# Keys and values projected in the Mamba chunks and carried to attention through DRAM

## The chip, the cores and the metric

The kernel runs on one core of a Trainium2 chip. The metric is the device time of one launch in microseconds. The core has five engines, each with its own queue of instructions: PE (TensorE, matmuls; its weight loads are shown as PEld), DVE (VectorE), ACT (ScalarE), POOL (GpSimd) and SP (SyncE, which here only issues DMAs). They meet at semaphores. An engine takes its instructions strictly in the order in which they are written, so an instruction that waits holds up all that stand behind it.

## What is computed

A decoder layer over x (16 batches, 256 tokens, 128 channels) and a context of 16 x 1601 x 64:

```python
# Mamba (S6) with two batches side by side: 64 inner channels, 32 states
y = layernorm(x); left, right = split(y @ W_up + b_up)
left = s6(silu(causal_dwconv(left)))            # 256 steps of h = dA*h + dB
x = layernorm(2*x + (left * silu(right)) @ W_down + b_down)
# cross attention, 16 heads of 8 channels
q, k, v = x @ Wq + bq, ctx @ Wk + bk, ctx @ Wv + bv
x = layernorm(x + softmax(q k^T / sqrt(8)) v @ Wo + bo)
# top-1 of 8 experts (128 -> 1024 -> 512 -> 128), residual and layernorm
```

The projections of keys and values, `ctx @ Wk` and `ctx @ Wv`, depend on inputs alone. They are what the change moves.

## The kernel before

The kernel has three stages, one behind the other, each a block in which all five engines run their own programs.

**Mamba** (`mamba_stage`). Eight pairs of batches. A pair has 8 chunks of 4 states, numbered c. For each chunk PE spreads the rows of B and C over the partitions (`spread`, into the banks ps_b and ps_c), ACT copies them out (`copy_b`, `copy_c`, b_sb and c_sb) and makes the decays (`exp_da`, four exponentials into dA), POOL makes dB (`delta_u_b`), DVE runs the recurrence as one scan of 1024 columns (L854, h) and multiplies h by C into hC for even chunks (L863), POOL for odd ones (L386), and PE sums hC over the states (`n_sum`, ps_y). Between these lie the pieces of the next pair (normalise, up projection, convolution, silu, delta) and of the last (`skip`, `apply_gate`, `down`, residual, layer norm). The order is written out by hand: `pair` in each engine's program says what stands in which chunk. The bank ps_bc holds the projection of B and C of the next pair and is used only in chunks 4 and 5.

At the start SP issues 21 loads of Mamba's inputs, 12 of its weights, three small ones, the eight of the experts' w1 (0.5 MB each) and then the zeros for x_slots (32 of 0.5 MB) (L296 to L340). Its queue runs in that order.

**Attention** (`attention_stage`). A loop over the 16 batches. Its unit of time is the step, 4 groups of heads times 13 tiles of keys, 52 in an iteration, written as 26 pairs of steps. In a pair of steps PE makes four score products (L1433, ps_s), of which ACT takes the exponential (L1521), 4 to 6 units for the next group's row maxima (L1390, ps_m), which DVE reduces (L1570), and the products of two earlier steps with V (L1402, ps_o). Everything else that PE does for a batch is a "round" through one bank, ps_x. The table `ROUNDS` says at which step each round stands; `bank_round` fills the bank and `drain` on ACT or DVE empties it; a round waits until the one before it is drained. For the next batch these are: four rounds "ctx" (transposes of the context, split in two fp32r parts), "x" and "q", four "k" and four "v". `units_at` deals out the 128 units of an iteration over the steps so that all have about equal cost by `ROUND_COST`.

On POOL, `split_keys` splits the context in two parts, `split` does it for keys and queries (kq into parts), `spread_q` and `spread_v` make qblk and V, and `copy_x` copies two tiles of x to xs for the round "x". SP loads the context of the batch after the next (`load_keys`), fills the stack from parts (`fill_stack`) and moves the row of maxima (`fill_row`).

**Experts** (`experts_stage`): 39 tiles of rows that the attention loop has scattered to x_slots.

## Time and profile before

| | us |
|---|---|
| median of three runs | 2293.04 |
| lowest and highest | 2285.30, 2293.76 |
| the profiled execution, its own time | 2285.05 |
| its span in the profile | 2280.9 |
| Mamba stage, about | 0 to 517 |
| opening of the attention stage, about | 517 to 574 |
| attention loop, 16 iterations, about | 574 to 2047 |
| experts, about | 2047 to 2281 |

The span runs from the first to the last instruction; the profiled execution's own time is 4 us longer, and lies at the low end of the three runs. In the views an engine's idle time is put down to what released it. Matmuls are pipelined, so that the records of neighbouring ones overlap: the time between two starts says more than the length of one.

### The profile page before, as it was taken

How to read it: one execution, taken by the hardware profiler on the slowest of the kernel's cores; microseconds unless marked ns; L12 is line 12 of the kernel's file. 1: busy time of each engine (PE TensorE's matmuls, PEld its weight loads, DVE VectorE, ACT ScalarE, POOL GpSimd, SP SyncE). 2: the span in 40 equal slices, each digit the busy share in tenths (PEclk: the TensorE clock that was granted, in tenths of full speed). 3: DMA queues.
4: the chain of work that ended last, by engine and by line, in shares of the span. 5: the costliest groups of instructions: out<-in, count | busy, mean ns of one | idle time of the engine just before them, and what ended most of it. 6: DMA issues, size and time to landing. Idle time of an engine off the chain costs nothing. (4 is left out here: it accounts for less than half of the span.)

```text
span 2280.9 us, 49691 instructions
## 1 busy us (share of the span) xinstructions
PE 1988.5 (87%) x13882; PEld 1375.4 (60%) x13883; DVE 1799.8 (79%) x3954; ACT 1347.5 (59%) x2667; POOL 877.0 (38%) x1324
## 2 busy tenths in 40 slices
PE   3566656665999999999999999999999999995997
PEld 2454545453666666666666666666666666663665
DVE  6999999987787777877877878778777787774554
ACT  3554444441666666666666666666666666662554
POOL 3555555564143244333432433334323343341222
PEclk8878787775999999999999999999999999995999
DMA  6400000003111121110211121202111112122100
GB/s 232 182 1 0 0 0 1 0 0 72 22 40 41 26 53 32 35 38 22 53 32 35 40 45 31 42 22 53 32 35 38 37 38 43 24 53 51 28 26 21
DMA packets 67877, 89.74 MB, mean 39 GB/s; under 512 B 41279, under 2 KB 54092, under 8 KB 67838
## 3 DMA queue, kind: packets, MB, share of 16 engines
q1 hardware_dynamic: 65502, 84.93, 15.6%
q0 software_dynamic: 2336, 4.35, 0.6%
q8 instruction: 17, 0.28, 0.1%
q14 instruction: 22, 0.18, 0.0%
HBM read 19.16 MB, written 21.71 MB: 18 GB/s over the span
## 5 line engine op out<-in xcount | busy, mean ns | idle before, releaser
L1570 DVE TENSOR_REDUCE mx<-ps_m 128x1 f32<-128x400 f32 (+1 forms) x2093 | 1076.2, 566 | 320.0 <-PE ps_m L1390 317.9
L1521 ACT ACTIVATE pT<-ps_s 128x512 f32<-128x512 f32 (+1 forms) x1664 | 862.0, 601 | 339.2 <-PE ps_s L1433 301.0
L1390 PE MATMUL ps_m<-stack,qblk 96*128 96x400 f32 (+1 forms) x2093 | 766.0, 375 | 12.8 <-DVE mx L1570 5.1
L1433 PE MATMUL ps_s<-qblk,stack 97*128 97x512 f32 (+1 forms) x1664 | 687.8, 413 | 12.5 <-ACT pT L1521 12.4
L1390 PEld LDWEIGHTS ps_m<-stack,qblk 96*128 96x128 f32 x2093 | 395.5, 191 | 210.6 <-DVE mx L1570 160.4
L1402 PE MATMUL ps_o<-pT,V 128*32 128x256 f32 (+1 forms) x6672 | 447.1, 385 | 0.0
L1433 PEld LDWEIGHTS ps_s<-qblk,stack 97*128 97x128 f32 (+1 forms) x1664 | 308.7, 186 | 128.5 <-ACT pT L1521 70.6
L1262 POOL TENSOR_TENSOR qblk<-stack,own 96x1024 fp32r<-96x1024 f32 x68 | 128.8, 1894 | 429.4 <-DMA stack<-parts 224.5
L1402 PEld LDWEIGHTS ps_o<-pT,V 128*32 128x32 f32 (+1 forms) x6672 | 174.3, 109 | 153.5 <-ACT pT L1521 52.4
L1255 POOL TENSOR_TENSOR parts<-kq,unit_col 128x1601 fp32r<-128x1601 f32 (+1 forms) x32 | 55.4, 1731 | 392.1 <-ACT kq L1473 390.9
L376 POOL TENSOR_TENSOR dB<-du,b_sb 128x1024 f32<-128x1024 f32 x56 | 172.7, 3084 | 74.0 <-ACT b_sb L574 65.8
L1272 POOL TENSOR_TENSOR V<-vn,bv 128x32 f32<-128x32 f32 (+1 forms) x884 | 188.1, 250 | 10.6 <-POOL qblk L1262 7.4
L447 PE MATMUL ps_y<-hC,ident 128*128 128x256 f32 x512 | 166.0, 486 | 10.6 <-DVE y L776 5.5
L854 DVE TENSOR_TENSOR_SCAN h<-dA,dB 128x1024 f32<-128x1024 f32 x64 | 172.0, 2688 | 0.8 <-ACT dA L581 0.7
L447 PEld LDWEIGHTS ps_y<-hC,ident 128*128 128x128 f32 x512 | 124.0, 251 | 38.4 <-DVE y L776 7.1
L386 POOL TENSOR_TENSOR hC<-h,c_sb 128x1024 f32<-128x1024 f32 x32 | 85.5, 2673 | 145.4 <-DVE h L854 83.0
L440 PE MATMUL ps_c<-bc,pick 128*128 128x256 f32 x256 | 52.3, 333 | 88.7 <-DVE hC L863 78.4
L581 ACT ACTIVATE dA<-delta,a_neg 128x255 f32<-128x255 f32 x256 | 108.5, 498 | 21.8 <-DVE h L854 16.2
L1809 POOL DMA_INDIRECT out_dram<-out_rows,idt x39 | 38.3, 983 | 167.6 <-DVE out_rows L2026 159.7
L440 PEld LDWEIGHTS ps_c<-bc,pick 128*128 128x128 f32 x256 | 41.2, 224 | 98.7 <-DVE hC L863 87.0
L574 ACT ACTIVATE b_sb<-ps_b 128x1024 f32<-128x1024 f32 x64 | 64.9, 1014 | 48.6 <-PE ps_b L440 48.6
L157 POOL DMA_INDIRECT x_slots<-xsc,slot x34 | 34.1, 1002 | 113.6 <-DVE slot L145 102.3
(312 smaller groups left out, 2191.4 us busy)
## 6 DMA issues: line engine op xcount, KB each, us to landing
stack<-parts SPq DMA_DIRECT2D x136, 232.1 KB, 3.4
x_slots<-zero SPq DMA_DIRECT2D x32, 516.0 KB, 15.6
stack<-parts SPq DMA_DIRECT2D x68, 200.1 KB, 2.7
keys<-in_ctx_dram SPq DMA_DIRECT2D x18, 384.0 KB
w<-in_L_ffn_w_dram SPq DMA_DIRECT2D x8, 512.0 KB, 7.3
xt<-x_slots SPq DMA_DIRECT2D x40, 64.5 KB, 1.8
stack<-parts SPq DMA_DIRECT2D x68, 32.0 KB, 2.3
w<-in_L_ffn_w_dram SPq DMA_DIRECT2D x8, 256.0 KB, 4.6
```

Of the source, the lines that this page charges most:

```text
L376: pool.tensor_tensor(out=dB[:, c % 2, :, :], in0=du[:, :].unsqueeze(1).to_broadcast([P, CH, L]), in1=b_sb[:, c % 2, :, :], op=ALU.mult).th ...
L440: last = pe.matmul(ps[:, n, :], pick[:, c * CH + n, :], bc[:, par, s, :], start=True, stop=True)
L447: last = pe.matmul(ps_y[:, 0:L], ident[:, :], hC[:, hc_buf(c), n, :], start=(c == 0 and n == 0), stop=(c == NCH - 1 and n == CH - 1))
L581: last = act.activation(dA[:, c % 2, n, 1:], delta[:, 1:], ACT.Exp, scale=a_neg[:, k:k + 1])
L854: dve.tensor_tensor_scan(flat(h[:, c % 2, :, :]), flat(dA[:, c % 2, :, :]), flat(dB[:, c % 2, :, :]), 0.0, ALU.mult, ALU.add).then_inc(S[" ...
L1262: pool.tensor_tensor(out=qblk[0:SR, g, :, :], in0=stack[0:SR, g, LK:].bitcast(F32).unsqueeze(1).to_broadcast([SR, HG, L]), in1=own[:, :, : ...
L1272: pool.tensor_tensor(out=V[0:p, t, heads, 0:DK], in0=vn[0:p, t, cols].rearrange("p (h d) -> p h d", d=DK), in1=b_v[0:p], op=ALU.add).then_ ...
L1390: pe.matmul(ps_m[:, m_buf(w), 0:cols], qblk[0:SR, g, head, P * tile:P * tile + P], stack[0:SR, g, k0:k0 + cols], start=True, stop=True).th ...
L1402: last = pe.matmul(ps_o[32 * h:32 * h + 32, g % 2, :], V[0:r, kt, HG * g + h, :], pT[0:r, s % (2 * PAIRED), h, :], start=(kt == 0), stop=( ...
L1433: pe.matmul(ps_s[0:r, half % 3, :, :], stack[0:SR + 1, g, P * kt:P * kt + r], qblk[0:SR + 1, g, 2 * i:2 * i + 2, :], start=True, stop=True ...
L1521: act.activation(pT[0:r, step % (2 * PAIRED), 2 * i:2 * i + 2, :], ps_s[0:r, half % 3, :, :], ACT.Exp, scale=DK ** -0.5).then_inc(S["exps" ...
L1570: dve.reduce_max(mx[:, par, u // 4, quarter:quarter + 1], ps_m[:, m_buf(w), 0:QUARTER[quarter][1]], AX.X).then_inc(S["reduced"], 1)
```

## The change

In the Mamba stage, new SBUF tensors hold the context of two batches (keys), its transpose (ctxT, even tiles in partitions 0 to 63, odd ones in 64 to 127) and two copies each of Wk and Wv; the outputs k_sb and v_sb lie in pick0, which is not used once it has been copied. A batch's projection is ten rounds through ps_bc: two of transposes, four for keys, four for values, now in fp32 matmuls over 64 rows in place of fp32r over 128. A pair has 20 rounds. `KV_AT` gives their number by chunk: 3, 3, 3, 3, 0, 3, 3, 2. PE fills (`kv_round`), ACT drains (`kv_drain`), and each round waits until the one before is drained. SP writes keys and values of each batch to DRAM and loads the context of later ones. ACT waits for the new weights ahead of its first copy of y.

In the attention stage the twelve rounds "ctx", "k" and "v" are gone from both tables, with the context's loads and splits. SP loads keys straight to kq and values to vn, for the batch after the next and for the next one. `copy_x` for the next round "x" stands at the end of the iteration before. The units are dealt out anew by the same rule.

```diff
+    KV = [("ctx", 0), ("ctx", 1)] + [("k", i) for i in range(4)] + [("v", i) for i in range(4)]
+    KV_AT = {0: 3, 1: 3, 2: 3, 3: 3, 5: 3, 6: 3, 7: 2}
+    KV_EARLY = 12
@@ Mamba, SP
             for e in range(E):
                 sp.dma_start(pre.w1[:, e, :].bitcast(F32), a["L0_ffn_w1"][e]).then_inc(pre.sems["weights_in"], 16)
+            for half in range(2):
+                rows = slice(DC * half, DC * half + DC)
+                sp.dma_start(wk2[rows, :], a["L0_xattn_Wk"]).then_inc(S["kvw_in"], 16)
+                sp.dma_start(wv2[rows, :], a["L0_xattn_Wv"]).then_inc(S["kvw_in"], 16)
+            sp.dma_start(bk[:, :], col(a["L0_xattn_bk"])).then_inc(S["kvw_in"], 16)
...
+            load_keys(0)
+            load_keys(1)
...
+            for n in range(NB):
+                base = len(KV) * n
+                if n + 2 < NB:
+                    sp.wait_ge(S["kv_full"], base + 2)
+                    load_keys(n + 2)
+                sp.wait_ge(S["kv_free"], base + 6)
+                sp.dma_start(pre.k_dram[n, :, :], k_sb[:, :, :].rearrange("p t c -> p (t c)")[:, 0:LK]).then_inc(S["k_out"], 16)
+                sp.wait_ge(S["kv_free"], base + 10)
+                sp.dma_start(pre.v_dram[n, :, :], v_sb[:, :, :].rearrange("p t c -> p (t c)")).then_inc(S["v_out"], 16)
@@ Mamba, PE
+            def kv_round(j, r):
+                kind, i = KV[r % len(KV)]
+                par = r // len(KV)
+                if not (isinstance(j, int) and j == 0 and r == 0):
+                    pe.wait_ge(S["kv_free"], j * KV_PAIR + r)
+                if kind == "ctx":
+                    if i == 0:
+                        pe.wait_ge(keys_in[par], j * 32 + 32)
+                    for n, t in enumerate(range(8 * i, min(8 * i + 8, KT), 2)):
+                        two = min(2, KT - t)
+                        last = pe.transpose(ps_bc[0:DC * two, P * n:P * n + P], keys[:, par, t:t + two, :].rearrange("p t d -> p (t d)"),
+                                            ident[:, :])
+                elif kind == "k":
+                    half, k0, tiles = k_tiles(i)
+                    rows = slice(DC * half, DC * half + DC)
+                    last = pe.matmul(ps_bc[:, 0:P * len(tiles)], wk2[rows, :], ctxT[rows, k0:k0 + P * len(tiles)], start=True, stop=True)
+                else:
...
+                    for n, t in enumerate(tiles):
+                        last = pe.matmul(ps_bc[:, P * n:P * n + P], ctxT[rows, P * (t // 2):P * (t // 2) + P], wv2[rows, :],
+                                         start=True, stop=True)
+                last.then_inc(S["kv_full"], 1)
@@ Mamba, ACT
+            def kv_drain(j, r):
...
+                if i == 0 and kind != "ctx" and not (isinstance(n, int) and n == 0):
+                    act.wait_ge(S["k_out" if kind == "k" else "v_out"], n * 16)
+                act.wait_ge(S["kv_full"], j * KV_PAIR + r + 1)
...
+            act.wait_ge(S["kvw_in"], 16 * 5)
             y_copy(0)
@@ attention
-ROUNDS = {2: ("norm", 3), 4: ("concat", 0), 5: ("out", 0), 6: ("x", 0), 7: ("q", 0), 8: ("ctx", 0), 9: ("max", 1),
-          10: ("ctx", 1), 11: ("ctx", 2), 12: ("ctx", 3), 14: ("k", 0), 15: ("k", 1), 16: ("norm", 0), 17: ("k", 2),
...
+ROUNDS = {2: ("norm", 3), 4: ("concat", 0), 5: ("out", 0), 6: ("x", 0), 7: ("q", 0), 9: ("max", 1), 16: ("norm", 0),
...
@@ attention, SP
+            load_k(0)
+            load_v(0)
             sp.dma_start(pre.br[:, :], row(a["L0_ffn_router_b"]).to_broadcast([P, E])).then_inc(pre.sems["br_in"], 16)
-            sp.wait_ge(S["keys2_ready"], 4)
-            load_keys(1)
             sp.wait_ge(S["parts_ready"], 4)
+            load_k(1)
             for g in range(G4):
                 fill_stack(0, g)
...
             with nc.Fori(0, NB, engines=[mybir.EngineType.SP], hint_back_edge=True) as b:
                 fill_row_at = lambda k: fill_row(round_of(b, "max", k), k % G4)
+                sp.wait_ge(S["v_ready"], b * (4 * KT) + 4 * KT)
+                load_v((b + 1) % NB)
                 fill_row_at(1)
-                sp.wait_ge(S["keys2_ready"], b * 4 + 8)
-                load_keys((b + 2) % NB)
+                sp.wait_ge(S["parts_ready"], b * 4 + 8)
+                sp.wait_ge(S["scores"], b * HALVES + 2 * KT)
+                fill_stack(b + 1, 0)
+                load_k((b + 2) % NB)
                 fill_row_at(2)
```

How instructions move, at three places. First SP in the opening of Mamba, where the loads of w1 are followed by the zeros; before:

```order
L332 DMA wr<-in_L_ffn_router_w_dram 128x8
L333 DMA b_raw<-in_L_ffn_b_dram 128x64
L334 DMA b_raw<-in_L_ffn_b_dram 128x8
L336 DMA w<-in_L_ffn_w_dram 128x1024 x8
L340 DMA x_slots<-zero 128x1032 [waits m_zero_ready]
```

And now (wk and wv are Wk and Wv, m_bk is the keys' bias):

```order
L364 DMA w<-in_L_ffn_w_dram 128x1024 x8
L367 DMA wk<-in_L_xattn_Wk_dram 64x128
L368 DMA wv<-in_L_xattn_Wv_dram 64x128
L367 DMA wk<-in_L_xattn_Wk_dram 64x128
L368 DMA wv<-in_L_xattn_Wv_dram 64x128
L369 DMA m_bk<-in_L_xattn_bk_dram 128x1
L374 DMA keys<-in_ctx_dram 128x12x64 [waits m_keys_padded]
```

The five small loads, for which ACT waits, stand behind the eight of w1.

Second, PE in a pair's first three chunks (the first pair); before:

```order
L440 MATMUL ps_b<-bc,pick 128x256 x8
L440 MATMUL ps_c<-bc,pick 128x256 x4
L440 MATMUL ps_b<-bc,pick 128x256 x4
L440 MATMUL ps_c<-bc,pick 128x256 x4
L447 MATMUL ps_y<-hC,ident 128x256 x4
L440 MATMUL ps_b<-bc,pick 128x256 x4
L440 MATMUL ps_c<-bc,pick 128x256 x4
```

And now, chunk 1 and the head of chunk 2:

```order
L495 MATMUL ps_b<-bc,pick 128x256 x4
L530 MATMUL ps_bc<-ctxT,wk 128x512
L495 MATMUL ps_c<-bc,pick 128x256 x4
L530 MATMUL ps_bc<-ctxT,wk 128x384
L502 MATMUL ps_y<-hC,ident 128x256 x4
L530 MATMUL ps_bc<-ctxT,wk 128x256
L495 MATMUL ps_b<-bc,pick 128x256 x4
L535 MATMUL ps_bc<-wv,ctxT 128x128 x4
L495 MATMUL ps_c<-bc,pick 128x256 x4
```

A round stands between the two spreads, one behind the second, and one behind the sum.

Third, ACT in the same two chunks; before:

```order
L574 ACTIVATE b_sb<-ps_b 128x1024 [waits m_db0_done,m_b_ps]
L581 ACTIVATE dA<-delta,a_neg 128x255 [waits m_scanned]
L581 ACTIVATE dA<-delta,a_neg 128x255 x3
L588 ACTIVATE c_sb<-ps_c 128x1024 [waits m_c_ps]
L554 ACTIVATE s_r<-d_r 128x256 [waits m_r_steps]
L538 ACTIVATE e_c<-n_c 128x256 [waits m_silu_steps]
L540 ACTIVATE l_c<-e_c,one_col 128x256 [waits m_c_exp]
L574 ACTIVATE b_sb<-ps_b 128x1024 [waits m_db_done,m_b_ps]
```

And now (the drains write to pick, in which keys and values lie):

```order
L666 ACTIVATE b_sb<-ps_b 128x1024 [waits m_db0_done,m_b_ps]
L703 ACTIVATE pick<-ps_bc,m_bk 128x4x128 [waits m_kv_full]
L673 ACTIVATE dA<-delta,a_neg 128x255 [waits m_scanned]
L673 ACTIVATE dA<-delta,a_neg 128x255 x3
L680 ACTIVATE c_sb<-ps_c 128x1024 [waits m_c_ps]
L703 ACTIVATE pick<-ps_bc,m_bk 128x3x128 [waits m_kv_full]
L646 ACTIVATE s_r<-d_r 128x256 [waits m_r_steps]
L630 ACTIVATE e_c<-n_c 128x256 [waits m_silu_steps]
L632 ACTIVATE l_c<-e_c,one_col 128x256 [waits m_c_exp]
L703 ACTIVATE pick<-ps_bc,m_bk 128x2x128 [waits m_kv_full]
L666 ACTIVATE b_sb<-ps_b 128x1024 [waits m_db_done,m_b_ps]
L707 ACTIVATE pick<-ps_bc 128x4x128 [waits m_kv_full]
```

The last drain of chunk 1 now stands behind s_r, which waits for DVE, and ahead of the next copy of b.

## Rows read from the trace of the kernel before

**Rows 1.** The page, busy tenths in 40 slices of the span.

```profile
PE   3566656665999999999999999999999999995997
DVE  6999999987787777877877878778777787774554
```

**Rows 2.** Busy time in three stretches: Mamba under the zeros, one pair, one iteration.

```profile
core 0: us, PE busy (x) PEld busy (x) DVE busy (x) ACT busy (x) POOL busy (x), PEclk, DMA share, GB/s
46.00:60.00 14.00, 6.36 (x24) 5.27 (x24) 13.79 (x9) 8.15 (x18) 8.23 (x3) 0.66 1.03 405
...
283.00:343.00 60.00, 35.19 (x157) 27.66 (x158) 59.93 (x68) 29.02 (x56) 32.86 (x11) 0.86 0.00 0
...
1127.70:1219.80 92.10, 90.80 (x728) 61.35 (x728) 72.17 (x178) 62.44 (x126) 33.64 (x69) 1.00 0.18 37
```

**Rows 3.** The copies of q; then PE's groups of rounds in one iteration, busy and mean.

```profile
L1475 ACT ACTIVATE kq<-ps_x,bq x16: 476/477/478, 589.2 to 1970.3; 128x256 f32<-128x256 f32 x16
...
L1363 PE MATMUL ps_x<-w_kv,ctxT 128*128 128x128 f32 (+1 forms) x26 | 3.3, 265 | 0.0
L1356 PE MATMUL ps_x<-ctxT,w_kv 128*128 128x512 f32 (+1 forms) x8 | 2.3, 368 | 0.0
L1333 PE MATMUL ps_x<-ident,keys 128*128 128x128 f32 (+1 forms) x13 | 2.0, 268 | 0.0
```

**Rows 4.** PE in order of time (start, length): two pairs of steps in the loop.

```profile
1166.33 0.40 PE L1433 MATMUL ps_s<-qblk,stack 97*128 97x512 f32 x1
...
1168.01 1.01 PE L1363 MATMUL ps_x<-w_kv,ctxT 128*128 128x128 f32 x8
1168.95 1.07 PE L1402 MATMUL ps_o<-pT,V 128*32 128x256 f32 x16
...
1171.27 0.45 PE L1433 MATMUL ps_s<-qblk,stack 97*128 97x512 f32 x1
...
1174.62 0.40 PE L1433 MATMUL ps_s<-qblk,stack 97*128 97x512 f32 x1
```

**Rows 5.** The start: ACT, SP and DVE in time, and the landing of L336.

```profile
24.75 0.60 ACT L526 ACTIVATE yT<-ps_t 128x512 f32<-128x512 f32 x1 [0.47 <-PE ps_t L416]
...
L336 SPq DMA_DIRECT2D w<-in_L_ffn_w_dram x8: 432/442/711, 28.0 to 31.6; - x8
...
DMA to landing us min/median/max: 3.6/7.3/10.7
...
46.17 2.29 DVE L854 TENSOR_TENSOR_SCAN h<-dA,dB 128x1024 f32<-128x1024 f32 x1 [0.17 <-ACT dA L581]
```

**Rows 6.** DVE in order of time, one pair of Mamba.

```profile
283.01 2.28 DVE L854 TENSOR_TENSOR_SCAN h<-dA,dB 128x1024 f32<-128x1024 f32 x1
...
296.37 2.28 DVE L854 TENSOR_TENSOR_SCAN h<-dA,dB 128x1024 f32<-128x1024 f32 x1
...
298.88 1.21 DVE L863 TENSOR_TENSOR hC<-h,ps_c 128x1024 f32<-128x1024 f32 x1
...
302.90 2.27 DVE L854 TENSOR_TENSOR_SCAN h<-dA,dB 128x1024 f32<-128x1024 f32 x1
...
307.76 4.43 DVE L854 TENSOR_TENSOR_SCAN h<-dA,dB 128x1024 f32<-128x1024 f32 x1
...
340.46 2.58 DVE L708 SCALAR_TENSOR_TENSOR n_r<-right 128x256 f32<-128x256 f32 x1
342.97 2.28 DVE L854 TENSOR_TENSOR_SCAN h<-dA,dB 128x1024 f32<-128x1024 f32 x1
```

**Rows 7.** ACT and PE in order of time, chunks 1 to 3 of that pair.

```profile
296.48 0.42 ACT L554 ACTIVATE s_r<-d_r 128x256 f32<-128x256 f32 x1 [5.35 <-DVE d_r L712]
...
290.75 3.78 PE L447 MATMUL ps_y<-hC,ident 128*128 128x256 f32 x8 [0.76 <-DVE y L776]
...
294.88 0.63 PE L440 MATMUL ps_c<-bc,pick 128*128 128x256 f32 x4
...
300.72 1.89 PE L447 MATMUL ps_y<-hC,ident 128*128 128x256 f32 x8
```

More of the change, by code:

```diff
@@ L179, in mamba_stage, with kv_rounds, k_tiles @@
     SUMS_AT = {1: (0,), 3: (2,), 4: (1,), 5: (4,), 6: (3,), 7: (6, 5)}
+    KV = [("ctx", 0), ("ctx", 1)] + [("k", i) for i in range(4)] + [("v", i) for i in range(4)]
+    KV_PAIR = 2 * len(KV)
+    KV_AT = {0: 3, 1: 3, 2: 3, 3: 3, 5: 3, 6: 3, 7: 2}
+    KV_EARLY = 12
+    assert sum(KV_AT.values()) == KV_PAIR
+    def kv_rounds(c):
+        n = sum(v for k, v in KV_AT.items() if k < c)
+        return list(range(n, n + KV_AT.get(c, 0)))
+    def k_tiles(i):
+        half, first = i % 2, 4 * (i // 2)
+        return half, P * first, list(range(2 * first + half, min(2 * first + half + 8, KT), 2))
     def hc_buf(c):
@@ L481, in pair @@
                         n_sum(j - 1, NCH - 1)
+                    if c > 4 and left_over:
+                        pe.wait_ge(S["bc_ready"], j + 2)
+                    for r in todo[0:1]:
+                        kv_round(j, r)
                     if c % 2:
@@ L502, in pair @@
                         down(j - 1)
+                    for r in todo[1:] if c == NCH - 1 else todo[2:]:
+                        kv_round(j, r)
             in_turn(pe, PAIRS, pair)
@@ L616, in pair @@
                     if c < NCH - 1:
-                        prepare(j, c + 1, not (first and c == 0))
+                        copy_b(j, c + 1, not (first and c == 0))
+                        for r in todo[0:1]:
+                            kv_drain(j, r)
+                        exp_da(j, c + 1, not (first and c == 0))
+                        todo = todo[1:]
                     if c == NCH - 1:
@@ L1327, in bank_round @@
                     pe.wait_ge(S["bank_free"], rounds - 2)
[L1328 to L1334 removed]
+                if kind == "x":
                     pe.wait_ge(S["xs_ready"], 1 if b is None else b * 2 + 2)
```

168 lines of the change are left out of this document (82 added, 86 removed).

## The prediction

> **What bounds the kernel now.** I read the page first, then the stretches, then for each stage the engines in order of time. The page shows two bounds, one after the other: in the first nine of the 40 slices DVE stands at 9 and PE at 5 or 6, from slice 11 on PE stands at 9 and DVE at 7 or 8 [rows 1]. In the Mamba stage a pair of batches takes 60.0 us, from the scan at 283.01 to the one at 342.97 [rows 6], and DVE is busy for 59.93 of them, PE for 35.19, ACT for 29.02 [rows 2]. In the attention loop one iteration takes (1970.3 - 589.2) / 15 = 92.07 us, by the copies of q, one in each [rows 3], and PE is busy for 90.80 of 92.10 us, DVE for 72.17 and ACT for 62.44 [rows 2]. What the change takes from the loop it takes from its bound; what it puts into Mamba it puts on two engines that are not the bound there. The experts' stage and the attention stage's opening are all but untouched.
>
> **What leaves the loop.** Each iteration loses 13 transposes of the context (L1333), 8 matmuls for keys (L1356) and 26 for values (L1363). Their groups are busy for 2.0 + 2.3 + 3.3 = 7.6 us of PE in one iteration [rows 3]. Count times mean would give 13.3 us, which is too much: a matmul's record holds its way through the pipeline. The start of the next group tells more: eight matmuls for values begin at 1168.01 and the next group at 1168.95, so one costs 0.118 us and 26 cost 3.1 us [rows 4], against 3.3 by the union. The same step is seen whole in [rows 4]: the pair of steps from 1166.33 to 1171.27, with two rounds for values and six units, takes 4.94 us, the next one, with a round "max" and five units, 3.35 us. Of the 1.59 us a unit is some 0.2. I take 7.3 us an iteration, between 6.5 (0.118 us for each of 34 matmuls and 13 transposes is 5.5, and 1 us for the eight round ends) and 8. The units are dealt out anew, but there are still 128 of them. Sixteen iterations give **-117 us** (-104 to -128).
> Is PE still the bound at 84.8 us? DVE needs 72.2 of them, ACT 62.4 less twelve copies of up to 0.6 us, some 56 [rows 2]. Both fit. The new waits in the loop are SP's: it waits until POOL has spread V (the end of `spread_v`, early in the iteration) before it loads the next values, and behind that wait stands the row of maxima for g = 1, wanted only after step 9; the load of keys stands behind the first fill of the stack. Each is 0.82 or 0.85 MB; the zeros of Mamba moved at 405 GB/s [rows 2], so a load is 2.1 us, and its user comes many steps later. The x that is copied an iteration early only takes 0.6 us of POOL to another place, and POOL is busy for 33.64 of 92.1 us [rows 2]. Zero for both. The split of the keys begins after the round for q instead of after that for keys and so has more slack than before.
>
> **The attention stage's opening.** DVE's memsets set its start, and DVE loses only two short instructions (the split of the weights, L1542 and L1544) ahead of the split of the keys; but the load of the second batch's keys now stands ahead of the first fill of the stack in SP's queue, 2.1 us. Together I take **+1 us** (-2 to +3).
>
> **What Mamba's start pays.** ACT's first copy of y (L526) ran at 24.75 us, after 0.47 us of waiting for PE [rows 5]. In the change ACT waits there for five small loads (Wk and Wv twice, bk), which SP issues behind the eight loads of w1. Those were issued from 28.0 to 31.6 us, and landed 3.6 to 10.7 us after their issue, the last near 42.3 if it is the one that took longest [rows 5]. Five more issues of some 0.6 us end near 35.3. On a queue that keeps its order they land at about 42.6, and all that follows the copy moves by 42.6 - 24.8 = 17.8 us: the first scan, at 46.17 now [rows 5], comes at 64. DVE has nothing else to do meanwhile. If small loads overtook the large ones they would land about 2 us after 35.3, and it would be 12.5. I take **+18**.
> The Trainium skill, DMA: Bandwidth & Descriptors, section "Queues, rings and completion order", says that one engine takes the descriptors of a ring in order, and that a semaphore's increment lands after that engine's earlier writes. By that it is 18, without it 12.5 and a forecast lower by 5 us; the landing times of w1 that grow from 3.6 to 10.7 us agree with it.
>
> **What each pair pays.** A pair gets 20 rounds, all through one bank, ps_bc: PE fills it, ACT drains it, and the next round waits for the drain. Prices: four fp32 matmuls of 256 columns (eight records) took 1.89 us at the high clock and 3.78 at the low one [rows 7], so a round of 512 columns costs PE about 0.9 or 1.85 us; the transposes less. ACT drains 512 columns in 0.60 us, as the copy of y [rows 5]; 22 drains, some shorter, are 12 us. So ACT goes from 29 to 41 of 60 us and PE from 35 to 48 at the high clock. Neither fills up, but the order matters. A chunk with three rounds reads: PE spreads b (0.6), round, spreads c (0.6), round, sum (1.8), round; ACT copies b (1.0), drain, four exponentials (1.7), in odd chunks copies c (1.0), drain, drain. Followed hand over hand at the high clock an odd chunk comes to 7.0 us and an even one to 6.2. DVE's scans begin at 283.01, 296.37 (two chunks on), 302.90 and 307.76 [rows 6]: 24.8 us for chunks 0 to 3, against 26 by the walk, and 35 us for the other four, against 24. Only the early chunks are too short.
> The place where it shows: ACT's sigmoid s_r waits for DVE's d_r and runs at 296.48 [rows 7]. The third round of chunk 1 is drained after it and the logarithm, near 298.3. Only then may PE start the first round of chunk 2, and only after that spread c, which now runs at 294.88 [rows 7] and would run at 299.4. DVE's product hC at 298.88 [rows 6] waits for it until 300.1. Behind it PE has another round ahead of `down`, so the residual after hC moves by 1.8 us, and the scans at 302.90 and 307.76 by about 2. Chunk 4 is 13 us long and has no round, and takes in the rest. So +2 at the high clock throughout. PE's granted clock is 0.86 on average now [rows 2], and falls after stretches in which PE had nothing to do; the rounds fill most of these, so I expect it higher, not 1.0. With some rounds at the low clock I take **+3.5** for each of six pairs in the middle, bounds 1 and 9. The first pair has shorter chunks: +4. In the last pair nothing of a next pair lies between DVE's scans, so the walk of 6.2 to 7.0 us shows in every chunk: +8. Its last round stands ahead of the last sum and `down`: +1.5. Sum: 21 + 4 + 8 + 1.5 = **+34.5** (8 to 75).
> The DMAs of this stage lie beside: the outputs of keys and values are 27 MB over 450 us, behind zeros that end near 87 us, and the first drain that waits for one comes at about 104 us.
>
> **Sum.** 2285.05 (span 2280.9) - 117 + 1 + 18 + 34.5 = 2221.6 us. The median of the three runs is 8 us above the profiled one, the lowest beside it; I put the forecast at **2224**.
>
> **The rivals.**
> 1. *Rounds hidden.* DVE's time in Mamba is partly waiting for POOL: n_r took 2.58 us for 256 columns, hC 1.21 for 1024 [rows 6]. If delays of ACT only shift POOL's products to places where DVE would have stood anyway, the pairs cost nothing: 2285 - 117 + 1 + 18 = 2187. For: several rows of a pair are as long as n_r. Against: hC waits on PE and ACT, not on POOL. Chance 0.13.
> The Trainium skill, SBUF — State Buffer, section "SBUF: two separate sides", says that DVE and GpSimd hold a shared port for whole instructions, one against the other; ACT and PE don't take part. By that rule added work of PE and ACT costs DVE nothing through the port, which would leave 2187; the row of n_r agrees with the lock, and no row yet shows what ps_bc costs.
> 2. *Mamba becomes PE's* (slower than before). At the low clock a chunk with three rounds comes to 10.8 us by the same walk, 60% over its time now. The place is chunks 1 to 3 and 5 to 7, PE's sum and rounds one behind another. If most of the stage runs so, a pair takes 76 us: 2285 - 117 + 1 + 18 + 8 x 16 = 2315. It decides from 12.3 us a pair on: then nothing is won. Against: the clock stood at 1.00 where PE was dense [rows 2]. Chance 0.10.
> 3. *The loop gives back half.* DVE or the hand-over of ps_s and ps_m sets the pair of steps (DVE is idle 20 us in an iteration, but unevenly: the layer norm's steps lie where the rounds of the context were, and these were its cover). Then only 3.6 us leave an iteration: 2285 - 58 + 53 = 2280. Against: the pair from 1171.27 took 3.35 us with five units [rows 4], 0.5 more than DVE's five reductions of 0.57. Chance 0.12.
> 4. *The change doesn't wait at the start*, because the five loads land early: 2204 to 2209. Chance 0.05.
>
> **How the numbers follow.** Forecast 0.60 (2195 to 2255), rival 1 0.13, 2 0.10, 3 0.12, 4 0.05. The range leaves out rival 2, the upper end of rival 3 and the forecast's own tails: 2178 to 2276. About 0.5% (11.5 us) is what a measurement of this kernel can tell from no change. Faster by more: forecast, 1, 4 and half of 3, 0.84. Within: the other half of 3, 0.06. Slower: rival 2, 0.10.
>
> **What would show it.** Right: DVE's first scan near 64 us with ACT idle ahead of the first copy of y; scans 63 to 64 us apart from pair to pair; DVE idle before hC of chunk 2, released by PE's spread c; iterations of 84 to 86 us with PE above 95% busy. Wrong: the copy of y before 40 us; pairs of 60 us or of over 70; a granted clock below 0.8 in Mamba; iterations of over 88 us, or DVE waiting less for PE in the loop than PE for DVE; or PE waiting for the stack's fill behind the new loads.

## The result, and the profile after

The changed kernel takes 2419.71 us (median of four runs, 2408.06 to 2423.51), the kernel before on the same chip 2289.17 us. The ratio is 1.0565, with a 95% interval of 1.0544 to 1.0586: slower by 5.6%, where 2224 us and "faster" were forecast. The profiled execution took 2423.51 us, its span is 2421.7 us. The two profiled spans differ by 140.8 us, and the terms of the prediction's own sum take that up, each measured between the same two instructions in both traces:

| stretch | before, us | after, us | difference | forecast |
|---|---|---|---|---|
| start to the first scan of Mamba | 46.2 | 63.8 | +17.7 | +18 |
| first to last scan | 456.7 | 516.7 | +60.0 | +33 |
| last scan to the attention stage's first instructions | 14.3 | 21.0 | +6.7 | +1.5 |
| these to the first score | 56.5 | 58.3 | +1.9 | +1 |
| first to last score (the loop) | 1473.0 | 1527.5 | +54.5 | -117 |
| sum | | | +140.8 | -63.5 |

So 171 of the 204 us between forecast and measurement lie in the loop, and 32 in the Mamba stage. First the page, as in [rows 1], now with PE's granted clock in tenths of full speed (full is 2.4 GHz, the low level of 1.2 GHz is half of it):

```profile
PE   2888898887599999999989999998999899995997
DVE  3888777865788888788788888888788887885454
PEclk9778887877599999999999999999999999996999
```

PE is no longer at 9 in every slice of the loop, and DVE is there at 8 more often than at 7. The windows of one middle pair of Mamba and of one iteration answer to [rows 2], and the third is a part of that iteration:

```profile
core 0: us, PE busy (x) PEld busy (x) DVE busy (x) ACT busy (x) POOL busy (x), PEclk, DMA share, GB/s
330.40:398.60 68.20, 57.65 (x239) 39.83 (x238) 55.05 (x67) 39.24 (x78) 30.86 (x12) 0.80 0.17 61
1233.60:1329.30 95.70, 88.68 (x682) 57.27 (x681) 77.98 (x178) 56.94 (x114) 29.70 (x65) 0.95 0.20 49
1251.00:1262.00 11.00, 7.45 (x39) 4.44 (x41) 8.57 (x17) 3.76 (x9) 4.43 (x4) 0.69 0.01 3
```

The iteration has grown from 92.1 to 95.5 us, although it has fewer instructions: 682 matmul records on PE against 728, with 178 on DVE in both. PE is idle for 7 us of it instead of 1.3. DVE has as many as before, and yet 5.8 us more of busy time. Three kinds of instruction hold 4.9 us of them, by their groups over the 17 executions. In the changed kernel:

```profile
L1702 DVE TENSOR_TENSOR a_mom<-a_st 128x2 f32<-128x2 f32 x17 | 47.0, 2767 | 0.0
L114 DVE TENSOR_TENSOR low<-lg,best 128x16 f32<-128x16 f32 x17 | 24.0, 1410 | 0.0
L1717 DVE TENSOR_TENSOR a_rr<-a_rr,a_ve 128x2 f32<-128x2 f32 x17 | 19.6, 1153 | 0.0
```

and the same three in the kernel before (L1626 is the layer norm's first step on its statistics, L112 the router's comparison, L1641 a step of the reciprocal root):

```profile
L112 DVE TENSOR_TENSOR low<-lg,best 128x16 f32<-128x16 f32 x17 | 2.8, 163 | 0.0
L1641 DVE TENSOR_TENSOR a_rr<-a_rr,a_ve 128x2 f32<-128x2 f32 x17 | 2.6, 151 | 0.0
L1626 DVE TENSOR_TENSOR a_mom<-a_st 128x2 f32<-128x2 f32 x17 | 2.5, 145 | 0.0
```

A step on two elements per partition takes 2.77 us instead of 0.145. In order of time around it (start and length in us; POOL, then DVE, then PE):

```profile
1248.20 3.54 POOL L1363 TENSOR_TENSOR parts<-kq,unit_col 128x1601 fp32r<-128x1601 f32 x2 [5.90 <-ACT kq L1559]
1251.82 3.85 POOL L1366 TENSOR_TENSOR parts<-kq,parts 128x1601 fp32r<-128x1601 f32 x2
```

```profile
1248.38 0.49 DVE L1700 BATCH_NORM_STATS2 a_st<-xb 128x6 f32<-128x128 f32 x2
...
1251.74 0.27 DVE L1659 CAST negT<-ps_x 8x128 fp32r<-8x128 f32 x1
1251.94 2.93 DVE L1702 TENSOR_TENSOR a_mom<-a_st 128x2 f32<-128x2 f32 x1
1254.80 0.14 DVE L1703 TENSOR_TENSOR a_mom<-a_st 128x2 f32<-128x2 f32 x1
...
1255.74 2.01 DVE L1646 TENSOR_REDUCE mx<-ps_m 128x1 f32<-128x400 f32 x4
```

```profile
1249.76 1.07 PE L1494 MATMUL ps_o<-pT,V 128*32 128x256 f32 x16
...
1256.36 0.70 PE L1482 MATMUL ps_m<-stack,qblk 96*128 96x400 f32 x1 [3.55 <-DVE mx L1646]
1256.99 1.94 PE L1494 MATMUL ps_o<-pT,V 128*32 128x256 f32 x16
```

DVE's step begins 0.12 us after POOL's second half of `split`. That half is two instructions, and the step ends with the first of them, at 1254.87 and 1254.86 us:

```profile
1251.82 3.05 POOL L1366 TENSOR_TENSOR parts<-kq,parts 128x1601 fp32r<-128x1601 f32 x1
```

In all 16 iterations of the loop the two ends lie within 0.02 us of each other: the step is held while POOL's instruction runs. Not every DVE step is. The reductions from PSUM keep their 0.57 us under POOL's instructions, and the layer norm's statistics (L1700), which read one tensor in SBUF, kept their 0.3 us in all 32 cases in which they ran wholly under `split`. Behind the held step stand the reductions that free PE's banks, so PE stands still for 3.55 us, and after that runs at its low clock: sixteen records take 1.94 us where they took 1.07 ahead of the gap, and the clock's mean is 0.69 over the 11 us of the third window. In the loop of the changed kernel the clock falls to its low level 31 times, each time behind a gap of 1.3 to 3.6 us on PE; before the change it stays at the high level from 578 us to the end of the loop. There `split` ran 20 us behind that step, while DVE did little but reductions from PSUM:

```profile
1146.30 0.14 DVE L1626 TENSOR_TENSOR a_mom<-a_st 128x2 f32<-128x2 f32 x1
```

```profile
1165.79 3.54 POOL L1255 TENSOR_TENSOR parts<-kq,unit_col 128x1601 fp32r<-128x1601 f32 x2 [23.36 <-ACT kq L1473]
1169.40 3.83 POOL L1258 TENSOR_TENSOR parts<-kq,parts 128x1601 fp32r<-128x1601 f32 x2
```

### The profile page after: what moved, and what is told of

It is laid out like the page before. It is cut to its first block and busy times, and to the rows that moved or that the text cites. A ratio compares the mean times of both kernels' runs of the same rounds, so it can differ in the third digit from the quotient of the medians.

```text
span 2421.7 us, 49188 instructions
## 1 busy us (share of the span) xinstructions
PE 2112.6 (87%) x13739; PEld 1390.9 (57%) x13740; DVE 1841.9 (76%) x3952; ACT 1334.9 (55%) x2639; POOL 800.6 (33%) x1258
## 3 DMA queue, kind: packets, MB, share of 16 engines
q1 hardware_dynamic: 71890, 140.10, 20.7%
## 5 line engine op out<-in xcount | busy, mean ns | idle before, releaser
L1482 PE MATMUL ps_m<-stack,qblk 96*128 96x400 f32 (+1 forms) x2093 | 804.3, 389 | 131.5 <-DVE mx L1646 104.9
L1482 PEld LDWEIGHTS ps_m<-stack,qblk 96*128 96x128 f32 x2093 | 411.7, 197 | 385.8 <-DVE mx L1646 308.1
L1494 PE MATMUL ps_o<-pT,V 128*32 128x256 f32 (+1 forms) x6672 | 480.5, 409 | 0.0
L1525 PEld LDWEIGHTS ps_s<-qblk,stack 97*128 97x128 f32 (+1 forms) x1664 | 316.9, 190 | 79.2 <-ACT pT L1600 16.2
L431 POOL TENSOR_TENSOR dB<-du,b_sb 128x1024 f32<-128x1024 f32 x56 | 150.8, 2692 | 160.7 <-ACT b_sb L666 152.5
L1380 POOL TENSOR_TENSOR V<-vn,bv 128x32 f32<-128x32 f32 (+1 forms) x884 | 187.9, 250 | 10.6 <-POOL qblk L1370 6.4
L982 DVE TENSOR_TENSOR_SCAN h<-dA,dB 128x1024 f32<-128x1024 f32 x64 | 164.1, 2563 | 20.2 <-ACT dA L673 20.2
L441 POOL TENSOR_TENSOR hC<-h,c_sb 128x1024 f32<-128x1024 f32 x32 | 96.9, 3027 | 153.3 <-ACT c_sb L680 137.8
L530 PE MATMUL ps_bc<-ctxT,wk 64*128 64x512 f32 (+2 forms) x128 | 87.3, 772 | 53.5 <-DVE bc L865 40.2
L703 ACT ACTIVATE pick<-ps_bc,m_bk 128x512 f32<-128x512 f32 (+1 forms) x64 | 38.6, 604 | 98.6 <-PE ps_bc L530 98.1
L535 PE MATMUL ps_bc<-wv,ctxT 64*128 64x128 f32 x416 | 75.7, 327 | 3.1 <-ACT pick L707 1.4
```

Of the source, the lines that this page charges most:

```text
L431: pool.tensor_tensor(out=dB[:, c % 2, :, :], in0=du[:, :].unsqueeze(1).to_broadcast([P, CH, L]), in1=b_sb[:, c % 2, :, :], op=ALU.mult).th ...
L441: pool.tensor_tensor(out=hC[:, hc_buf(c), :, :], in0=h[:, 1, :, :], in1=c_sb[:, :, :], op=ALU.mult).then_inc(S["hc_odd"], 1)
L982: dve.tensor_tensor_scan(flat(h[:, c % 2, :, :]), flat(dA[:, c % 2, :, :]), flat(dB[:, c % 2, :, :]), 0.0, ALU.mult, ALU.add).then_inc(S[" ...
L1380: pool.tensor_tensor(out=V[0:p, t, heads, 0:DK], in0=vn[0:p, t, cols].rearrange("p (h d) -> p h d", d=DK), in1=b_v[0:p], op=ALU.add).then_ ...
L1482: pe.matmul(ps_m[:, m_buf(w), 0:cols], qblk[0:SR, g, head, P * tile:P * tile + P], stack[0:SR, g, k0:k0 + cols], start=True, stop=True).th ...
L1494: last = pe.matmul(ps_o[32 * h:32 * h + 32, g % 2, :], V[0:r, kt, HG * g + h, :], pT[0:r, s % (2 * PAIRED), h, :], start=(kt == 0), stop=( ...
```

## Experiments

**Pairs of steps.** An iteration has 26 pairs of steps, numbered 0 to 25 here. The median lengths by place, in us, changed in this way (e1, e5 and e6 are the next three kernels):

| pair | before | after | e1 | e5 | e6 |
|---|---|---|---|---|---|
| 5 | 4.67 | 8.27 | 3.68 | 3.68 | 3.68 |
| 8 | 4.63 | 5.34 | 3.93 | 3.93 | 3.93 |
| 12 to 14 | 10.6 | 9.5 | 20.7 | 9.5 | 9.5 |
| 21 | 3.73 | 6.82 | 5.26 | 5.31 | 3.87 |
| iteration | 92.1 | 95.5 | 99.4 | 88.1 to 89.6 | 86.65 |

Three places are too long: pair 5 (L1702), pair 8 (L1717, under POOL's spread for the first group) and pair 21 (L114, under the spread for the third). A spread is POOL's product that makes qblk for one group.

**e1_split_late**: `split` kept away from the layer norm's steps.

```diff
                 pool.wait_ge(S["bank_free"], round_of(b, "q", 0))
+                pool.wait_ge(S["scores"], b * HALVES + 2 * 20)
                 split(b * 4 + 4)
```

> The changed kernel with one wait more: POOL starts the split of keys and queries (L1363, L1366) only when the scores of step 20 are done, about where it ran before the change. Theory A (POOL's split now meets DVE's small layer-norm steps with two SBUF inputs, which stand behind it; PE starves and its clock falls): the pairs of steps of 8.3 us and 5.3 us go back to about 3.2 and 3.8, the one of 6.8 us near step 42 stays, so an iteration takes 87 to 88 us instead of 95.5 and the span 2290 to 2300 us. Rival (the new loads of keys and values, or the stack's fill behind them, hold the loop up): no change, 95 us an iteration and 2420 us.

Measured: 2477.42 us, slower still. Pairs 5 and 8 did what was expected (the spread for the first group comes behind the split and moved with it), but pairs 12 to 14 took 20.7 us together instead of 9.5. The group of the scores names what they wait for, the transfer of the row of maxima:

```profile
L1526 PE MATMUL ps_s<-qblk,stack 97*128 97x512 f32 (+1 forms) x1664 | 706.3, 424 | 113.2 <-DMA qblk<-negT 105.1 <-ACT pT L1601 8.0
```

SP issues its work in the order of its program, and `fill_row_at(2)` stands there behind the wait for the split (`parts_ready`). It went out at 1297.61 us, and the scores of the third group began at 1303.46, after 5.39 us of waiting. The total missed; it says nothing against the cause, which the next two kernels test without that by-effect.

**e5_row_first** and **e6_both_apart**: both keep e1's wait. e5 sends the row ahead of SP's wait for the split; e6 also holds the third spread until the comparison is done.

```diff
                 fill_row_at(1)
+                fill_row_at(2)
                 sp.wait_ge(S["parts_ready"], b * 4 + 8)
...
                 load_k((b + 2) % NB)
-                fill_row_at(2)
```

```diff
                     pool.wait_ge(S["scores"], b * HALVES + 2 * KT * (g + 1))
+                    if g == 2:
+                        pool.wait_ge(pre.sems["routed"], b * ROUTE + 3)
                     spread_q(g, b * 4 + g + 5)
```

> POOL's split of k and q is held until ten pairs of steps of the iteration are done, as in e1_split_late, and SP now sends the row of the third group ahead of its wait for that split, which e1 left behind it. e1 took the long DVE steps away (pairs of steps 5 and 8 fell from 8.27 and 5.34 us to 3.68 and 3.93) and gave 7 to 10 us per iteration back at pairs 12 to 14, where the scores of the third group waited for that row. Theory C (DVE's small steps of the layer norm with two SBUF inputs wait for POOL's split, the reductions behind them come late, PE stands still and then runs at its low clock): both gains stay and the loss goes, iteration 95.5 - 4.6 - 1.4 = 89.5 us, time 2420 - 16 x 6.0 = 2324 us, mean of the step a_mom<-a_st 0.15 us instead of 2.77. Rival (the split is late for whatever place it has, since the stack's transfers and spreads behind it then come too late): pairs 12 to 14 or later ones stay long, time 2400 to 2480 us.

> e5 and one more wait: POOL starts its spread of q for the third group only when DVE has done the third routing step, so that it can't meet the comparison low<-lg,best (1.41 us on average in the changed kernel, 0.16 in the kernel before, where it ended at 1203.60 us and the spread began at 1203.64). Theory C: pair of steps 21 falls from 6.8 us to the 3.7 of before, 3.1 x 16 = 50 us less than e5, 2324 - 50 = 2274 us. Rival (PE's idle time there has another cause, the low clock or the logits): pair 21 stays near 6.8 us and the time at e5's.

Measured: e5 2309.28 us, e6 2279.39 us; against the kernel before 1.0104 (1.0068 to 1.0141) and 0.9959 (0.9946 to 0.9971). Moving POOL's work in time alone, and one row of SP's with it, takes 140 us from the changed kernel, 138 of them in the loop. The same three groups in e6:

```profile
L114 DVE TENSOR_TENSOR low<-lg,best 128x16 f32<-128x16 f32 x17 | 2.8, 167 | 0.0
L1720 DVE TENSOR_TENSOR a_rr<-a_rr,a_ve 128x2 f32<-128x2 f32 x17 | 2.6, 152 | 0.0
...
L1705 DVE TENSOR_TENSOR a_mom<-a_st 128x2 f32<-128x2 f32 x17 | 2.4, 144 | 0.0
```

and one iteration of it, to be laid beside the one above:

```profile
1256.60:1343.30 86.70, 85.21 (x688) 55.70 (x684) 71.76 (x179) 56.94 (x114) 29.71 (x66) 1.00 0.22 54
```

DVE's busy time is back from 77.98 to 71.76 us and the clock is at 1.00 again. The cause of the loop's loss is settled by this. The kernel before had escaped the third place by a hair: its comparison ended at 1203.60 us, and POOL's spread began at 1203.64.

```profile
1203.44 0.16 DVE L112 TENSOR_TENSOR low<-lg,best 128x16 f32<-128x16 f32 x1
```

```profile
1203.64 1.94 POOL L1262 TENSOR_TENSOR qblk<-stack,own 96x1024 fp32r<-96x1024 f32 x1 [11.88 <-PE ps_s L1433]
```

**e13_one_input**: which steps are held? The router's comparison is done as two, each with one tensor and one number per partition.

```diff
-        return dve.tensor_tensor(out=pre.low[:, :, :], in0=pre.lg[:, :, :], in1=pre.best[:, :].unsqueeze(2).to_broadcast([P, 2, E]), op=ALU.is_lt)
+        dve.tensor_scalar(pre.low[:, 0, :], pre.lg[:, 0, :], pre.best[:, 0:1], None, ALU.is_lt)
+        return dve.tensor_scalar(pre.low[:, 1, :], pre.lg[:, 1, :], pre.best[:, 1:2], None, ALU.is_lt)
```

> The changed kernel with one DVE step in another form: the comparison low<-lg,best, a tensor with a broadcast second tensor from SBUF (1.41 us on average, since it meets POOL's spread of q), becomes two comparisons with a scalar per partition, which read one tensor each. Everything else, the step place<-low,num right behind it included, still reads two. Theory (only a DVE step with two tensors from SBUF is held by POOL's running instruction): low takes under 0.2 us each and the wait moves to the next such step, place (0.28 us on average so far), which takes 1 us or more; iteration and time unchanged, 2415 to 2425 us. Rival (any DVE step that touches SBUF is held): low keeps 1.2 us or more in its first half and place stays at 0.28.

Measured: 2419.81 us (one run). The times are those of the rival:

```profile
L114 DVE TENSOR_SCALAR low<-lg,best 128x8 f32<-128x8 f32 x17 | 24.0, 1411 | 0.0
L1707 DVE TENSOR_SCALAR a_mean<-a_mom 128x2 f32<-128x2 f32 x17 | 10.4, 611 | 0.6
L115 DVE TENSOR_SCALAR low<-lg,best 128x8 f32<-128x8 f32 x17 | 5.4, 320 | 0.0
L117 DVE SCALAR_TENSOR_TENSOR place<-low,num 128x16 f32<-128x16 f32 x17 | 4.0, 236 | 0.6
```

A step that reads one tensor is held just as long (1.411 us against 1.410), and in the changed kernel too a_mean, also of one tensor, takes 0.61 us instead of 0.17. "Two tensors" is too narrow a condition. But the rival's wording, any DVE step that touches SBUF, is too wide: the layer norm's statistics read SBUF under `split` and were not held. The router's maximum (`best`), a reduction, took 0.159 us in both kernels, but no row has it under POOL's instruction. The Trainium skill, SBUF — State Buffer, section "Who interferes with whom", counts tensor_scalar among the instructions that can take both of DVE's ports and then contend with GpSimd; the rows of e13 agree, with 1.411 us.

**The Mamba stage.** Two changes of the rounds, apart and together, and the stage without them. e3 rounds the context and the weights once and multiplies in a single pass (fp32r), so that part of the precision is left out; e10 puts all rounds of chunks 2 and 5 at the chunk's end, PE's and ACT's alike (`at_end` is true there); e8 does both; e7 leaves the rounds and their drains out, and keys and values are then not computed. The first diff is from e3, the second from e10.

```diff
-        ctxT = sb("ctxT", [P, -(-KT // 2) * P])
+        ctxT = sb("ctxT", [P, -(-KT // 2) * P], F32R)
...
-                    last = pe.matmul(ps_bc[:, 0:P * len(tiles)], wk2[rows, :], ctxT[rows, k0:k0 + P * len(tiles)], start=True, stop=True)
+                    last = pe.matmul(ps_bc[:, 0:P * len(tiles)], wk3[rows, :], ctxT[rows, k0:k0 + P * len(tiles)], start=True, stop=True)
...
+            act.activation(wk3[:, :], wk2[:, :], ACT.Copy).then_inc(S["kvw_r"], 1)
```

```diff
-                    for r in todo[0:1]:
+                    for r in [] if at_end else todo[0:1]:
                         kv_round(j, r)
...
-                    for r in todo[1:] if c == NCH - 1 else todo[2:]:
+                    for r in todo if at_end else todo[1:] if c == NCH - 1 else todo[2:]:
                         kv_round(j, r)
```

> The changed kernel with the matmuls for keys and values in fp32r, with no low part: the context's transpose and both weights are rounded to fp32r, which leaves out part of the precision; rounds, drains and their order stay. Theory B (PE's own time in the rounds, at the low clock after it waited for bc, lengthens chunks 5 to 7 and 2): pairs take 60 to 62 us, the last scan comes near 530, span 2370 us. Rival (the order hand over hand, each round waiting for ACT's drain, is what costs): pairs stay at 65 us or more, span 2400 us or more.

> e3_fp32r (single-pass multiplication of keys and values, middle pairs 64.9 us, 2389 us) with all rounds of chunks 2 and 5 at the chunk's end, behind the down projection and the sums. In e3 what is left over the kernel before is chunk 2 alone (10.8 us against 6.5): PE stood 2.8 us before its first value round, waiting for ACT's drain of the last key round, which ACT reached only after DVE's d_r; ps_c, the down projection and DVE behind it came late. Theory E (PE stands behind ACT's queue, not PE's time): chunk 2 falls by 3 to 4 us, middle pairs to 61 to 62 us, time 2389 - 7 x 3.5 = 2365 us. Rival (the rounds' time on PE at its low clock is what counts, wherever they stand): chunk 2's loss moves to chunk 3 and 4, pairs stay at 65 us, time 2385 to 2400 us.

> The changed kernel with nothing but e8's placing: all rounds of chunks 2 and 5 at the chunk's end, the multiplication as in the changed kernel (full precision). Theory E (order: PE stood behind ACT's drains, and the row of work at low clock that began in chunk 5 made chunk 7 and 0 late): chunks 2 and 7 both lose most of their excess (2.3 and 4.2 us), middle pairs 62 to 64 us, time 2420 - 7 x 5 = 2385 us. Rival (PE's time at its low clock fills the chunks, so that only the cheaper multiplication of e3 helps): middle pairs stay at 66 us or more, time 2400 us or more.

> Leaves out all key and value rounds and their drains in the Mamba chunks (the stores to DRAM and the key loads stay, and keys and values are not computed); the attention loop is the changed kernel's. Theory: the rounds alone make the Mamba stage longer, so the middle pairs return from 68.3 us to 60.0, first to last scan from 516.7 us to 456.6, and the tail behind the last scan from 21.0 to 14.3: 2420 - 60 - 7 = 2353 us. Rival (the transfers, key loads and stores in the Mamba stage cost part of it): middle pairs stay over 61.5 us and the time over 2370 us.

Measured, with one middle pair of each and the distances of its scans from chunk to chunk, all in us:

| kernel | time, us | middle pair | chunks 0, 2, 3, 5, 6, 7 |
|---|---|---|---|
| before | 2289.17 | 60.0 | 7.6, 6.5, 4.9, 8.9, 7.3, 5.8 |
| after | 2419.71 | 68.2 | 10.6, 8.7, 4.9, 6.9, 9.9, 10.0 |
| e7, no rounds | 2361.03 | 60.0 | 7.6, 6.5, 4.9, 8.9, 7.3, 5.8 |
| e3, single pass | 2389.42 | 64.8 | 8.2, 10.8, 4.9, 8.9, 7.3, 5.8 |
| e10, moved | 2423.66 | 68.4 | 9.6, 9.8, 8.8, 8.9, 7.3, 5.8 |
| e8, both | 2375.40 | 61.5 | 7.6, 6.8, 7.1, 8.9, 7.3, 5.8 |

e7 shows that the rounds are the whole price of the pairs and that the transfers beside them cost nothing. Its time lies 8 us above the expected one, 6 of them in the loop, which it does not touch. e3's pairs lie between its theory and its rival, e8's are as expected, with a time 10 us above. With full precision the pairs are less regular: first to last scan took 516.7 us in the changed kernel, and 514.7, 502.7, 509.8 and 512.2 in e1, e5, e6 and e13, whose Mamba program is the same. The windows of a middle pair of e3, e10 and e8, in this order:

```profile
313.60:378.40 64.80, 50.40 (x204) 37.39 (x204) 59.62 (x67) 38.66 (x79) 31.14 (x11) 0.79 0.18 64
```

```profile
335.40:403.80 68.40, 57.75 (x241) 42.40 (x240) 56.87 (x68) 39.42 (x79) 29.95 (x11) 0.80 0.17 61
```

```profile
307.10:368.60 61.50, 46.06 (x204) 35.16 (x204) 56.71 (x67) 39.12 (x79) 30.99 (x12) 0.83 0.19 68
```

The granted clock hardly differs, 0.79 to 0.83; PE's time is what falls. In chunks 5 to 7 either cure can be enough: e3 has the lengths of before there in all its middle pairs, e10 in three of five. In chunks 2 and 3 the amount of work decides. In e3 chunk 2 was a matter of order (PE stood 2.82 us before its first round for values, behind ACT's drain), and the move is worth 3.3 us a pair. The row of that wait in e3:

```profile
328.96 1.12 PE L537 MATMUL ps_bc<-wv,ctxT 64*128 64x128 f32 x4 [2.82 <-ACT pick L705]
```

With full precision the moved rounds hold up the spread of b behind them, and through ACT and POOL the next scan; the rows are POOL's and DVE's in e10:

```profile
365.29 2.37 POOL L431 TENSOR_TENSOR dB<-du,b_sb 128x1024 f32<-128x1024 f32 x1 [9.51 <-ACT b_sb L669]
```

```profile
367.78 2.29 DVE L988 TENSOR_TENSOR_SCAN h<-dA,dB 128x1024 f32<-128x1024 f32 x1 [6.01 <-POOL dB L431]
```

So e10 gained nothing and my expectation for it missed; its rival came true. What chunks 6 and 7 gave back, 6.8 us, chunks 2, 3 and 5 took in the pair of the table. The late chunks of the changed kernel itself, PE from the start of chunk 5:

```profile
362.08 0.82 PE L495 MATMUL ps_b<-bc,pick 128*128 128x256 f32 x4
370.22 2.07 PE L530 MATMUL ps_bc<-ctxT,wk 64*128 64x512 f32 x2 [7.32 <-DVE bc L865]
372.23 1.22 PE L495 MATMUL ps_c<-bc,pick 128*128 128x256 f32 x4
373.38 2.07 PE L530 MATMUL ps_bc<-ctxT,wk 64*128 64x512 f32 x2
375.38 3.78 PE L502 MATMUL ps_y<-hC,ident 128*128 128x256 f32 x8
379.09 1.65 PE L530 MATMUL ps_bc<-ctxT,wk 64*128 64x384 f32 x2
```

Since ps_bc is also the bank of the next pair's projection, PE may not begin until DVE has made bc; it stands for 7.32 us, and then does three rounds, two spreads and a sum in a row at the low clock (the sum 3.78 us, as the slow one of [rows 7]). DVE waits for ps_c (2.56 us, at 384.22), for ACT's b_sb and for dA behind it (2.07 us, ahead of the scan at 398.50).

**The start.** e4 puts the five small loads ahead of w1; e11 also moves ACT's wait for them from its first copy of y to the front of the pairs.

```diff
-            for e in range(E):
-                sp.dma_start(pre.w1[:, e, :].bitcast(F32), a["L0_ffn_w1"][e]).then_inc(pre.sems["weights_in"], 16)
...
             sp.dma_start(bk[:, :], col(a["L0_xattn_bk"])).then_inc(S["kvw_in"], 16)
+            for e in range(E):
+                sp.dma_start(pre.w1[:, e, :].bitcast(F32), a["L0_ffn_w1"][e]).then_inc(pre.sems["weights_in"], 16)
```

```diff
-            act.wait_ge(S["kvw_in"], 16 * 5)
             y_copy(0)
...
             exp_da(0, 0, False)
+            act.wait_ge(S["kvw_in"], 16 * 5)
```

> The changed kernel with the five small loads that ACT waits for issued ahead of the eight loads of w1. If the 17.8 us of the start are that wait alone, they land near 33 us, ACT's first copy of y runs there instead of at 42.6, and the first scan comes at 53 to 55 us instead of 64: span about 2411 us. If something else holds the start, the scan stays at 64 us.

> The changed kernel with the start alone mended: the five small loads of the key and value weights ahead of the experts' first weights, and ACT's wait for them moved from its first copy of y to in front of the pairs. In the changed kernel ACT could have copied y at 24 us and did at 42.4 behind that wait; in e4 (order of loads alone) at 33.0, with the first scan at 54.4. Theory: first scan at 46 us as in the kernel before, time 2420 - 18 = 2402 us. Rival (the first round of chunk 0 then waits for its keys, which land after 40 us): first scan at 46 but the first chunks longer by as much, time 2410 to 2420 us.

Measured: first scan at 63.83 us in the changed kernel, 54.38 in e4, 46 in e11. ACT's first copy of y, in the changed kernel and then in e4:

```profile
42.42 0.60 ACT L618 ACTIVATE yT<-ps_t 128x512 f32<-128x512 f32 x1 [18.42 <-DMA m_bk<-in_L_xattn_bk_dram]
```

```profile
32.96 0.60 ACT L618 ACTIVATE yT<-ps_t 128x512 f32<-128x512 f32 x1 [8.92 <-DMA m_bk<-in_L_xattn_bk_dram]
```

But the times, 2416.25 us (one run) and 2411.46, lie within the changed kernel's own 2408 to 2424 us, so a gain in the whole is not shown. The stretches show where it went: the first pair took 61.1 us in the changed kernel, 66.7 in e4 and 70.2 in e11. In e11 ACT names why:

```profile
94.77 0.69 ACT L703 ACTIVATE pick<-ps_bc,m_bk 128x512 f32<-128x512 f32 x1 [13.57 <-DMA k_dram<-pick]
```

and SP's queue shows the store of the keys behind the 32 writes of zeros:

```profile
45.04 38.93 SPq L382 DMA_DIRECT2D x_slots<-zero  x32
...
87.00 1.47 SPq L389 DMA_DIRECT2D k_dram<-pick  x1
```

So 9 of the 18 us at the start only hid the next wait; e11's rival was right on the time, with another wait than it named.

**Versions that beat both kernels.** e9 joins e6, e3's single pass, e8's placing and e11's start; e12 also issues the zeros two at a time behind each batch's stores.

```diff
-            for q in range(E * ROOM // P // 8):
-                sp.dma_start(v[:, 8 * q:8 * q + 8, :], zero[:, :, :]).then_inc(pre.sems["slots_zeroed"], 16)
...
+                for q in range(E * ROOM // P // 8 * n // NB, E * ROOM // P // 8 * (n + 1) // NB):
+                    sp.dma_start(v[:, 8 * q:8 * q + 8, :], zero[:, :, :]).then_inc(pre.sems["slots_zeroed"], 16)
```

> Everything that the runs found, on the changed kernel: e6 (split and third spread kept apart from DVE's small steps, third row ahead), e3's single-pass multiplication, e8's placing of the rounds of chunks 2 and 5, the five small loads ahead of the experts' first weights, and ACT's wait for them only in front of the pairs. Additive sum: e6's 2279 us, whose Mamba stage took 509.7 us from first to last scan, minus 40 (469.3 in e8) and minus 18 for the start (first scan at 46 us instead of 64) = 2221 us, which would be 0.971 of the kernel before. Rival (the savings hide one another, or the clock of the Mamba stage falls with less work on PE): 2240 to 2280 us.

> e9_all with the 32 writes of zeros to the slots in DRAM no longer issued in a row at the start but two after each batch's stores. In e11_start and e9_all ACT waits in chunk 6 of the first pair for the store of the first keys (13.57 us in e11, before it drains at 94.77 us), and SP has issued that store only behind the 32 writes (45.0 to 84.0 us). Theory: chunk 6 of the first pair falls from 15.3 us to about 9, the first pair from 66.3 us to 60 to 62, the later ones stay at 61.5: 2232 - 5 = 2227 us. Rival (the writes, 2 x 516 KB beside each pair's stores, hold the stores of the other pairs up, which are waited for by the next batch's first drains): pairs of 63 us or more, 2235 to 2250 us.

Measured: e9 2232.42 us, 0.9761 (0.9747 to 0.9775) of the kernel before; e12 **2222.83 us**, 0.9707 (0.9693 to 0.9721). The first pair fell from 66.3 us to 57.9 between them. e12 is 197 us below the changed kernel, but not all of that was side effects: both versions multiply keys and values in a single pass, with part of the precision left out, and in e3 (one run) that alone was worth about 30 us. Neither the repairs together at full precision nor the kernel before with a single pass in its own loop was run, so 2.9% is not shown to be what the move itself is worth. At full precision the best that was measured is e6, 0.4% below the kernel before.

## Why the prediction was wrong

**The loop, -117 forecast and +54.5 measured: this is the step that failed.** The work that left PE does show: the 23 pairs of steps without a collision fell together from 79.0 to 75.2 us. Two sentences went wrong. "Zero for both", said of the new waits and of the moved copy, and "the split of the keys begins after the round for q instead of after that for keys and so has more slack than before": I asked of a moved POOL operation only whether its user gets it in time, and counted its start at nothing. An earlier start was the harm. It put 7.4 us of POOL onto a stretch where DVE works on the layer norm's operands in SBUF with the reductions that PE waits for queued behind, and the spreads behind the split met two more such steps. In the prediction the Trainium skill's rule of the shared port (SBUF — State Buffer, section "SBUF: two separate sides") was weighed for PE's and ACT's added work in Mamba alone; for the moved split it would have been the rival that came true, and [rows 6] had shown its price, n_r with 2.58 us for 256 columns. e5 and e6 take the collisions away, and 138 of the 171 us with them (first to last score 1389.2 us in e6). Rival 3 named the layer norm's steps but expected PE's cover to be missing there, not DVE to be held, and its price, half of the gain, was a third of the real one.

**The size of the gain.** Free of collisions an iteration takes 86.65 us, so 5.4 us leave it and not 7.3 (the first one takes 91.2). "PE is still the bound at 84.8 us" was nearly so: 85.21 of 86.70 us. PE's busy time fell by 5.6 us (90.80 to 85.21) and its idle time rose by 0.2, so nearly all of the other 1.9 us lie in the size that was taken for the rounds, 7.3 us. The prediction's own count of 47 instructions had come to 5.5 before it added the ends of the rounds; why the rest did not show was not tested.

**Mamba's pairs, +33 forecast and +60.0 measured** (with the tail +66.7, inside the bounds of 8 and 75). The first pair took 4.2 us more and the last 8.0, where 4 and 8 were forecast; the miss is in the six between, with 47.8 us instead of 21. The place that was named is there: chunk 2 grew by 2.2 us, 2 were forecast. What failed is the sentence that chunk 4 "takes in the rest": chunks 5 to 7 and 0 of the next pair were walked only at the high clock, and the wait of chunk 5's first round for bc was not priced. With the next pair's chunk 1 they cost the other 6 us a pair. The forecast that the rounds fill PE's gaps and raise the clock missed: it is 0.80, against 0.86 in the window of [rows 2]. The tail cost 6.7 us, not 1.5: PE has three rounds with nine value matmuls (18 records) still to do when the last scan has begun, two of them ahead of the last spread of c, where one round was counted. Rival 2 was right on the mechanism at 8 us a pair instead of 16.

**The opening, +1 forecast, +1.9 measured**: right. **The start, +18 forecast, +17.7 measured**: right, and by the mechanism: ACT's first copy of y ran at 42.42 us, e4 moved it with the loads to 32.96. The Trainium skill, DMA: Bandwidth & Descriptors, section "Queues, rings and completion order", has the descriptors of a ring taken in order, and the trace agrees: of the 9.46 us that came back in e4, 3.81 are the earlier issue of the last small load (30.57 us against 34.38), and 5.65 its landing, 2.39 us after the start of the issue with the loads of w1 behind it and 8.04 with them ahead, as ACT's copy shows. What I had not asked is what those 18 us covered; e11 shows that half of them would have been waited for elsewhere.

The forecast's time, 2224 us, was reached in the end by e12, but through four repairs (the loop, the order of the rounds, the start, the zeros) and a cheaper multiplication that the change does not contain; that is chance and no merit of the sum.

## What to carry to other kernels

When a change frees one engine, look at what it lets another engine begin earlier, and lay that new time over what DVE does then: POOL's long instructions in SBUF held even two-element steps of DVE, those on two tensors and the tensor_scalar ones, and such a hold costs what stands behind it in DVE's queue, plus the low clock that PE has after its gap. The cure here was a wait on a semaphore at two places, so that POOL's work runs while DVE reads PSUM; but check what stands behind POOL's result in the queue of SP before moving it (e1). And a gain or loss at the start of a stage counts only up to the next wait that it had hidden.
